# A 32-image, four-layer kernel: the steps ahead of the first image and behind the last one, laid out as streams by the planner

## The chip, the cores and the metric

One core of one Trainium2 chip runs the whole program. The metric is the device time of one execution in microseconds (us). Five instruction queues are in play: TensorE (PE in the rows, PEld its weight loads), VectorE (DVE), ScalarE (ACT), GpSimd (POOL), and SyncE (SP), which issues all transfers. Each queue runs its instructions in the order in which they are written, and waits on semaphores where an instruction needs what another engine makes.

## The reference, cut to what matters

The input is 32 images of 128 channels by 32x32 tokens. Four residual layers follow each other, each on a group-normalised copy of x (`_gn`, 32 groups).

```
x = x + conv3x3(gn(x)) + bias                 # layer 0
x = x + mamba4(gn(x))                         # layer 1: 1x1, batch norm, relu, state-space scan in 4 directions, 1x1, batch norm, relu
x = x + coordinate_mamba(gn(x))               # layer 2: two short scans over row and column means, gates, x * out1
x = x + quantum(gn(x))                        # layer 3: 4 angles a token, a fixed 4-qubit circuit of 2 layers, back to 128 channels
```

Layer 1 holds most of the work: in each direction a recurrence `h = exp(dt*A)*h + (dt*u)*B`, `y = sum_n h*C` with 256 channels and 16 states over 1024 tokens. Some things depend on the weights alone and are made once: the input projection times the four taps of the short convolution, `exp(A_log)` negated, the batch norms' scale and shift, the out projection times the 1x1 that follows it, and the circuit's unitary, as products of gate matrices.

## The kernel before, in words

Channels lie on the 128 partitions. An image's layer 1 is cut into 128 units (`UNITS`): 4 directions times 2 halves of the channels times 16 states. A unit is a decay (ACT, L1102), an input (POOL L912, or a spread on PE and a product on DVE, L1415 and L1392), a scan (DVE L1403), a product with C for two units at once (POOL L929) and a sum (PE L1430). Beside the units of an image run side steps, such as matmuls, activations and small vector operations. They are the rest of this image's layer 1, the first two layers' start for the next image (`front`, `operands`, `timestep`) and the layers 1 to 3 of the image before (`mix`, `back`).

The order of side steps against units is set ahead by a planner, `lay`. It is given streams, that is lists of steps (name, engine, PSUM bank, what it comes after). Within a stream each step waits for the one before it. Streams run beside each other, and at each point the planner gives an engine the ready step with the earliest due time, by the costs of `SIDE_COST`. Two PSUM banks, the halves of the tile `work`, are handed out to groups of steps that name the same bank. There are three plans: `first`, `mid` (used for 30 images, three to a turn of a hardware loop, so ten turns) and `last`.

Two stretches have no units beside them. The list `before` is what comes ahead of the first image's first unit: `setup()` (what is made from the weights), `setup2()` (the circuit's last products) and `begin = front() + operands(0) + timestep(0, 0)` for image 0. The list `finish` is `mix() + back(False)` for the last image, behind its last unit. Both are not planned: `in_turn` makes one line of them, in which each step waits for the one written before it, whatever its engine.

```
in_turn = lambda steps: [(0, name, e, second(bank), [steps[i - 1][0]] if i else ["start"])
                         for i, (name, e, bank, _) in enumerate(steps)]
before, finish = in_turn(lead + lead2 + begin), in_turn(mix() + back(False))
```

Names and lines that return below, for the stretch ahead of the first unit:
- `small_bf16` (DVE L1126), `fuse` (DVE L1130, 8 steps), `diag` (L1134), `a_exp` (ACT L955), `a_neg`, `a_neg2` (DVE L1136, L1138), the `bn_` steps (DVE L1145 to L1155, `bn_rstd` on POOL L871).
- `mixw` (PE L1415, `work<-wk,c_rows`) and `mixw_copy` (DVE L1158), four times.
- The circuit: `q_` steps (DVE), `q_sin` (ACT L959), `gate` (DVE L1184), `kron` (DVE L1352 to L1365), four DMAs (SP L789, L790), `m1`, `tt`, `blocks`, `postw` (PE L1415, `work<-c_rows`), `blocks_mask` (DVE L1197), `postw_mask` (DVE L1203, 8 steps).
- `front`: `moment` (ACT L966), `group_mean` (PE), `group_neg` (ACT L969), `group_eps` (DVE L1206), `group_rstd` (POOL L873), `norm` (ACT L977), `conv0` (PE, `work<-padded,wk`), `keep0`, `add0` (ACT L1025), the second norm, `nin` (PE), `h1` (ACT L980).
- `operands(0)`: `conv_in` (PE, `work<-h_new,fused`), `silu` (ACT L984), `xproj` (PE, `work<-u_conv,wk`), `part`, `dt_cb_rows` (ACT L995, L991), `rest` (PE). `timestep(0, 0)`: `dt_proj` (PE, `work<-stack,smallw`), `dt_abs`, `dt_relu`, `dt_exp`, `dt_ln` (ACT), `dt_add` (PE, `work<-du,wk`), `dt_copy` (ACT L1014), `dt_u` (DVE L1209), for each half of the tokens.
- SP stores the B and C rows (L795) and then fills the rings `b_rows` and `c_rows` (L808, L814). The matrices of the set-up share their memory with `c_rows`, so these loads wait until the set-up has read them.

In `finish`, layer 2's small scans run four times, for m and h in 0, 1. `dta2` (POOL L879), `decay2` (ACT L1050), `start2` (DVE L1252), `spread2` (PE), `input2` (DVE L1254), `scan2` (DVE L1256), a second `spread2`, `prod2` (L1258), `ysum2` (L1260). `du2` is POOL L875.

Of the kernel before, what the change touches and what calls it, by code (L numbers as in the profile page):

```python
# [33 lines left out]
IMAGES, P, SIDE = 32, 128, 32  # L34
# [25 lines left out]
NQ = 4  # L60
# [182 lines left out]
def setup():  # L243
    s = [(("zero",), "G"), (("small_bf16",), "D")]
    s += [(("fuse", f, k), "D") for f in range(2) for k in range(TAPS)]
    s += [(("diag", h), "D") for h in range(HALVES)]
    s += [(("a_exp",), "A"), (("a_exp2",), "A"), (("a_neg",), "D"), (("a_neg2",), "D")]
    for b in ("bn1", "bn2", "bn"):
        s += [(("bn_eps", b), "D"), (("bn_rstd", b), "G"), (("bn_scale", b), "D"), (("bn_ms", b), "D"),
              (("bn_shift", b), "D")]  # L250
    s += [(("bn_bias",), "D"), (("bn_bias2",), "D")]
    for f in range(2):
        for h in range(HALVES):
            s += [(("mixw", f, h), "P"), (("mixw_copy", f, h), "D")]
    s += [((k,), "D") for k in ("q_sum", "q_diff", "q_quarter", "q_up", "q_down", "q_frac")]
    s += [(("q_sin",), "A")]
    s += [(("gate", k), "D") for k in range(8)] + [(("gate_negs",), "D")]
    for n in range(3):
        s += [(("kron", n, 0), "D"), (("kron", n, 1), "D"), (("kron", n, 2), "D")]
    return [step(*x) for x in s]  # L260


def setup2():

    s = [(("m1",), "P"), (("m1_copy",), "D"), (("q_neg",), "D"), (("tt",), "P"), (("tt_copy",), "D"),
         (("blocks",), "P"), (("blocks_mask", 0), "D"), (("blocks_mask", 1), "D"), (("postw",), "P")]
    s += [(("postw_mask", j), "D") for j in range(CH)]
    return [step(*x) for x in s]

# [10 lines left out]
             "result": .75, "group_rstd": .55, "take": 1.2, "du2": .7, "dterm2": .7, "dadd2": .7, "yz2": .7}  # L280
# [142 lines left out]
def lay(streams, kind, pace, soon_within=SOON, shifts=()):  # L423
# [3 lines left out]
    programs = unit_programs(kind)  # L427
# [15 lines left out]
    free, at = dict(dict.fromkeys("PADG", 0.) if kind == "first" else LAG), dict.fromkeys("PADG", 0)  # L443
# [68 lines left out]

def image_plan(first, last):

    kind = "first" if first else "last" if last else "mid"

    def held_back(steps, *after):
        (name, e, bank, more), *rest = steps
        return [step(name, e, bank, (*more, *after))] + rest
# [42 lines left out]
    if plan is None:  # L562
        raise ValueError("the steps do not fit")
# [1158 lines left out]
```

## Time and profile before

| what | value |
|---|---|
| median of 3 runs | 14399.69 us (14397.65 to 14402.41) |
| the profiled execution, its own time | 14395.42 us |
| its span, first to last instruction | 14393.6 us |
| instructions | 192290 |
| busy: POOL, DVE, PE, ACT | 95%, 91%, 87%, 68% |
| mean granted clock of TensorE | 0.913 of full |
| first decay of image 0 (first unit) | at 140.43 us of the span |
| last unit's sum done, `take` on DVE | at 14248.59 us |

The page gives busy shares of the whole span. Nearly all of it is the 32 images' units, on which the change has no instruction. What the change moves lies in the first 140 us and the last 145 us, and those are read in the timeline: each line there is the start, the duration, the engine, the source line, the operation and its tiles, a count where several were merged, and in square brackets how long the engine had been idle and what ended that.

### The profile page before, as it was taken

The numbers are of one execution on the slowest core, as the hardware profiler recorded it, in microseconds if no ns is written. First come the engines' busy times: TensorE is split into PE (matmuls) and PEld (weight loads), VectorE is DVE, ScalarE is ACT, GpSimd is POOL, SyncE is SP. The second block draws the span as 40 slices with busy tenths as digits, with TensorE's granted clock in tenths as the row PEclk, the third lists the DMA queues.
The fourth block names the chain that finished last, engine by engine and source line by source line (L and its number), as shares of the span: only waits on it lengthen the run. The fifth ranks groups of instructions, "written<-read, shape, count | busy, mean of one in ns | idle before, by whom it ended". The sixth has DMA issues, their size and how long they took to land.

```text
span 14393.6 us, 192290 instructions
## 1 busy us (share of the span) xinstructions
PE 12580.1 (87%) x60956; PEld 7931.6 (55%) x60956; DVE 13058.6 (91%) x8941; ACT 9857.1 (68%) x12122; POOL 13616.6 (95%) x4234
## 2 busy tenths in 40 slices
PE   6888888888888888888888888888888988888886
PEld 3555555555555555555555555555555555555554
DVE  6999999999999999999999999999999999999995
ACT  4676766767767667677677676776776766767764
POOL 6999999999999999999999999999999999999995
PEclk8999999989999998999899999989998999999997
DMA  4666656656566556566566665656665556656553
GB/s 167 238 224 227 226 225 233 230 221 224 224 229 231 223 222 230 222 233 230 218 226 226 231 229 223 226 223 226 235 225 225 223 225 229 231 223 226 221 225 120
DMA packets 582417, 3200.81 MB, mean 222 GB/s; under 512 B 65874, under 2 KB 65882, under 8 KB 319074
## 3 DMA queue, kind: packets, MB, share of 16 engines
q1 hardware_dynamic: 581346, 3187.71, 59.0%
q8 instruction: 528, 8.65, 0.2%
q14 instruction: 543, 4.45, 0.1%
HBM read 3124.53 MB, written 46.14 MB: 220 GB/s over the span
## 4 chain that ended last, share of the span: by engine, by line
POOL 64%; issue 26%; PE 7%; DVE 2%; ACT 1%; POOLq 1%; DMA 0%; DVEq 0%; SPq 0%; ACTq 0%
POOL ring L929 44%; POOL ring L912 19%; PE work L1415 4%; PE y_acc L1430 2%; DVE ring L1403 1%; POOL yz L879 1%; PE slot L1415 0%; POOL gn L873 0%; POOLq L927 0%; DVE slot L1392 0%; PE y_acc L1415 0%; ACT du L1004 0%; ACT work L1006 0%; ACT L945 0%; ACT du L1009 0%
## 5 line engine op out<-in xcount | busy, mean ns | idle before, releaser
L929 POOL TENSOR_TENSOR ring<-ring,c_rows 128x2048 f32<-128x2048 f32 x2048 | 9291.8, 4542 | 425.9 <-DVE ring L1403 421.8
L1403 DVE TENSOR_TENSOR_SCAN ring<-ring,slot 128x1024 f32<-128x1024 f32 x2304 | 5265.0, 2285 | 237.5 <-ACT ring L1102 1.9
L1430 PEld LDWEIGHTS y_acc<-wk,ring 128*128 128x128 f32 x32768 | 4169.5, 153 | 1819.9 <-issue 920.2
L1430 PE MATMUL y_acc<-wk,ring 128*128 128x128 f32 x32768 | 4712.0, 294 | 369.2 <-POOL ring L929 254.7
L912 POOL TENSOR_TENSOR ring<-du,b_rows 128x1024 f32<-128x1024 f32 x1792 | 4248.6, 2372 | 74.1 <-DVE du L1209 67.9
L1403 DVE TENSOR_TENSOR_SCAN ring<-slot,ring 128x1024 f32<-128x1024 f32 x1792 | 4069.3, 2271 | 143.2 <-POOL ring L912 74.9
L1102 ACT ACTIVATE slot<-dt,a_neg 128x1024 f32<-128x1024 f32 x1792 | 1998.7, 1115 | 1593.1 <-DVE ring L1403 1584.4
L1392 DVE TENSOR_TENSOR slot<-du,slot 128x1024 f32<-128x1024 f32 x2304 | 2789.0, 1211 | 155.2 <-PE slot L1415 103.4
L1102 ACT ACTIVATE ring<-dt,a_neg 128x1024 f32<-128x1024 f32 x2304 | 2593.3, 1138 | 56.8 <-PE y_acc L1430 24.9
L1415 PE MATMUL slot<-stack,sel 96*128 96x512 bf16 x4608 | 1510.8, 412 | 816.8 <-DVE ring L1403 756.6
L1415 PE MATMUL work<-h_new,fused 128*128 128x512 f32 x4096 | 2045.6, 609 | 111.1 <-ACT yz L1020 43.0
L945 ACT ACT_TABLE_LOAD x1142 | 1465.2, 1283 | 20.1
L1415 PEld LDWEIGHTS slot<-stack,sel 96*128 96x128 bf16 x4608 | 364.9, 102 | 1952.8 <-DVE ring L1403 1471.4
L1415 PEld LDWEIGHTS work<-h_new,fused 128*128 128x128 f32 x4096 | 711.9, 193 | 724.5 <-issue 498.7
L1415 PE MATMUL work<-padded,wk 128*128 128x512 f32 (+1 forms) x1792 | 992.9, 646 | 65.2 <-ACT stack L995 31.8
L1415 PE MATMUL work<-du,wk 128*128 128x512 f32 x1024 | 626.0, 697 | 79.0 <-ACT du L1012 78.9
L1014 ACT ACTIVATE dt<-work 128x512 f32<-128x512 f32 x512 | 305.0, 596 | 569.3 <-PE work L1415 564.8
L1415 PE MATMUL work<-stack,smallw 8*128 8x512 f32 x1024 | 619.7, 686 | 76.5 <-DVE du L1209 44.4
L1209 DVE TENSOR_TENSOR du<-work,u_conv 128x512 f32<-128x512 f32 x512 | 345.4, 675 | 354.5 <-ACT dt L1014 354.2
L995 ACT ACTIVATE stack<-work 32x512 bf16<-32x512 f32 x768 | 449.9, 586 | 244.5 <-PE work L1415 229.5
L1004 ACT ACTIVATE du<-work,wk 128x512 f32<-128x512 f32 x512 | 350.4, 684 | 312.2 <-PE work L1415 302.8
L1415 PE MATMUL work<-u_conv,wk 128*128 128x512 f32 x1024 | 555.9, 647 | 7.5 <-ACT stack L995 2.9
(173 smaller groups left out, 10096.1 us busy)
## 6 DMA issues: line engine op xcount, KB each, us to landing
c_rows<-cb_rows_scratch SPq DMA_DIRECT2D x2048, 1024.0 KB, 4.7
b_rows<-cb_rows_scratch SPq DMA_DIRECT2D x1792, 512.0 KB, 5.5
x_next<-in_x SPq DMA_DIRECT2D x32, 512.0 KB, 5.5
x_new_scratch<-x_next SPq DMA_DIRECT2D x32, 512.0 KB, 6.6
h_old<-h_new SPq DMA_DIRECT2D x32, 512.0 KB, 3.4
x_old<-x_new_scratch SPq DMA_DIRECT2D x32, 512.0 KB, 6.6
out<-x_old SPq DMA_DIRECT2D x32, 512.0 KB, 2.9
cb_rows_scratch<-stack SPq DMA_DIRECT2D x128, 96.0 KB
```

Of the source, the lines that this page charges most:

```text
L912: pool.tensor_tensor(ring[:, u % RING, :], du[:, h, :], b_rows[:, j % B_BUFS, :], ALU.mult).then_inc(pool_input, 1)
L929: pool.tensor_tensor(pair, pair, c_rows[:, k % CB_BUFS, :, :], ALU.mult).then_inc(prod_ready, 1)
L945: act.preload_act_table_set(name)
L995: ins = act.activation(half(stack[r, d % 2, :], c), w[r, :], ACT.Copy)
L1004: ins = act.activation(half(du[:, h, :], c), w, ACT.Abs, bias=kc("dt_b", h, h + 1))
L1014: ins = act.activation(half(dt[:, name[2], :], name[3]), w, ACT.Copy)
L1102: act.activation(slot, dt[:, h, :], ACT.Exp, scale=a_neg[:, h * NST + n:h * NST + n + 1]).then_inc(decay_ready, 1)
L1209: ins = dve.tensor_tensor(half(du[:, h, :], c), w, half(u_conv[:, d % 2, h, :], c), MUL)
L1392: dve.tensor_tensor(operand[u % 2], du[:, h, :], operand[u % 2], MUL).then_inc(input_ready, 1)
L1403: dve.tensor_tensor_scan(slot, a, b, 0.0, MUL, ADD).then_inc(scan_done, 1)
L1415: return pe.matmul(out_ap, w, x, start=start, stop=stop, skip_group_check=True)
L1430: ins = pe.matmul(chunk(out_t, j), chunk(x, j), kc("ident"), is_transpose=True, start=start and j % (BANK // P) == 0, stop=stop, skip_grou ...
```

## The change

`setup()` and `setup2()` become `set_up()`, which returns six streams: `zero`, the weights, the decays, the batch norms' scales, the mixes and the circuit. `begin_plan` lays them by the planner beside `front() + operands(0)` and `timestep(0, 0)`, which is a stream of its own. The kind is "begin", which has no units. `finish_plan` lays `mix() + back()` beside a stream of the four `dta2`, `decay2`, `start2`. The plans of the images are laid from the same steps and costs as before. The set-up's matmuls and copies use the bank that the planner gives (`w`) instead of the start of `work`. Where the line of steps had given them for free, waits are written: ACT and PE wait for the seven weight transfers, SP for the last readers of the shared memory.

```diff
-def setup():
-    s = [(("zero",), "G"), (("small_bf16",), "D")]
...
-def setup2():
...
+def set_up():
+
+    weights = [step(("small_bf16",), "D")] + [step(("fuse", f, k), "D") for f in range(2) for k in range(TAPS)]
+    weights += [step(("diag", h), "D") for h in range(HALVES)]
+    decays = [step(("a_exp",), "A"), step(("a_exp2",), "A"), step(("a_neg",), "D"), step(("a_neg2",), "D")]
+    scales = []
     for b in ("bn1", "bn2", "bn"):
...
+    circuit += [step(("m1",), "P", "m1", [("h1", 1)]), step(("m1_copy",), "D", "m1"), step(("q_neg",), "D"),
...
+    return [[step(("zero",), "G")], weights, decays, scales, mixes, circuit]
...
-             "result": .75, "group_rstd": .55, "take": 1.2, "du2": .7, "dterm2": .7, "dadd2": .7, "yz2": .7}
+             "result": .75, "group_rstd": .55, "take": 1.2, "du2": .7, "zero": 2.5, "fuse": .43, "kron": 1.5, "gate": .17, "bn_rstd": .55, "m1": 2., "postw_mask": .35, "dterm2": .7, "dadd2": .7, "yz2": .7}
...
-    programs = unit_programs(kind)
+    programs = unit_programs(kind) if kind in ("first", "mid", "last") else dict.fromkeys("PADG", [])
...
+def best_plan(streams, kind, paces):
+    plan, length = min((lay(streams, kind, pace) for pace in paces), key=lambda x: x[1])
...
+def begin_plan():
+
+    f, o, t = front(), operands(0), timestep(0, 0)
+    h1, silu = ([x[0] for x in f].index(("nin", 0)), 0)
+    f = held_back(f[:h1], ("zero",)) + held_back(f[h1:], ("bn_shift", "bn1"))
+    o = held_back(o, ("fuse", 1, TAPS - 1))
+    t = held_back(t, ("a_neg2",), ("diag", HALVES - 1))
+    return best_plan([f + o, t] + set_up(), "begin", PACES)
+
+
+def finish_plan():
+
+    decays = [x for m in range(2) for h in range(HALVES) for x in decays2(m, h)]
+    return best_plan([mix() + back(), decays], "finish", PACES)
...
-            sp.wait_ge(*done(NONE, before_n[before[lead2_at - 1][1]]))
+            sp.wait_ge(*done(NONE, before_n[("kron", 2, 2)]))
...
-            sp.wait_ge(*done(NONE, before_n[before[begin_at - 1][1]]))
+            for last_use in (("postw_mask", CH - 1), ("mixw_copy", 1, HALVES - 1), ("fuse", 1, TAPS - 1)):
+                sp.wait_ge(*done(NONE, before_n[last_use]))
...
+            act.wait_ge(weights_in, 16 * 7)
...
-                    ins = dve.tensor_scalar(mixw[:, f, h, :], work[:, 0:P], 0.25, None, MUL)
+                    ins = dve.tensor_scalar(mixw[:, f, h, :], w[:, 0:P], 0.25, None, MUL)
...
+            pe.wait_ge(weights_in, 16 * 7)
```

How it moves instructions is shown at three places. The first is PE's queue from its start. In it `wk,c_rows` is `mixw`, `c_rows` is the circuit, `gn,wk` is `group_mean`, `padded,wk` is `conv0`, `h_new,wk` is `nin`, and `h_new,fused` is `conv_in`. Before:

```order
L1415 MATMUL work<-wk,c_rows 128x128 x4
L1415 MATMUL work<-c_rows 16x16 x8
L1415 MATMUL work<-c_rows 128x32
L1415 MATMUL work<-c_rows 128x128
L1415 MATMUL work<-gn,wk 128x2
L1415 MATMUL work<-padded,wk 128x512 x9
```

And now, from `nin` on (before it one `mixw` stands ahead of `group_mean`, one behind the second `conv0` of the first half, one ahead of the last `conv0`, one behind `keep0`):

```order
L1427 MATMUL work<-h_new,wk 128x512 x2
L1427 MATMUL work<-h_new,fused 128x512
L1427 MATMUL work<-c_rows 16x16 x4
L1427 MATMUL work<-h_new,fused 128x512 x2
L1427 MATMUL work<-c_rows 16x16 x4
L1427 MATMUL work<-h_new,fused 128x512
L1427 MATMUL work<-c_rows 128x32
L1427 MATMUL work<-h_new,fused 128x512 x4
L1427 MATMUL work<-c_rows 128x128
L1427 MATMUL work<-h_new,fused 128x512 x8
```

The circuit's matmuls, which stood ahead of everything of the image, now stand between the `conv_in` of image 0.

The second place is DVE's queue from its start, where `gn` is the first group norm's `group_eps`, for which the front waits. Now:

```order
L1157 TENSOR_SCALAR bnw<-wk 128x1
L1138 CAST negsel<-wk 96x96
L1139 TENSOR_SCALAR sel<-wk 96x96
L1142 SCALAR_TENSOR_TENSOR fused<-c_rows 128x256 x5
L1159 TENSOR_TENSOR bnw<-bnw,wk 128x1
L1161 TENSOR_TENSOR bnw<-bnw,wk 128x1
L1163 TENSOR_TENSOR bnw<-wk,bnw 128x1
L1142 SCALAR_TENSOR_TENSOR fused<-c_rows 128x256 x3
L1146 TENSOR_SCALAR diag_d<-wk 128x128
L1148 TENSOR_SCALAR a_neg<-a_neg 128x32
L1218 TENSOR_SCALAR gn<-work,gn 128x1
```

Before, `group_eps` stood behind the last `postw_mask`, with all of the set-up ahead of it. Now the second `diag`, `a_neg2`, the scales of the other two batch norms, the mixes' copies and the whole circuit stand behind it.

The third place is DVE's queue in the finish, at the first of the four small scans (`MEMSET yz` is `start2`). Before:

```order
L1252 MEMSET yz 128x16
L1254 TENSOR_TENSOR work<-m,work 128x512
L1256 SCALAR_TENSOR_TENSOR yz<-yz,work 128x512
L1258 TENSOR_TENSOR work<-yz,work 128x512
L1260 TENSOR_REDUCE m<-work 128x32
L1252 MEMSET yz 128x16
```

And now:

```order
L1266 TENSOR_TENSOR work<-m,work 128x512
L1264 MEMSET yz 128x16
L1268 SCALAR_TENSOR_TENSOR yz<-yz,work 128x512
L1264 MEMSET yz 128x16
L1270 TENSOR_TENSOR work<-yz,work 128x512
L1272 TENSOR_REDUCE m<-work 128x32
L1264 MEMSET yz 128x16
L1266 TENSOR_TENSOR work<-m,work 128x512
```

`start2`, the end of a decay's chain, now runs up to two scans ahead of the scan that uses it.

## Rows read from the trace of the kernel before

**Rows 1.** The page, part 1: busy us, share of the span, instructions.

```profile
PE 12580.1 (87%) x60956; PEld 7931.6 (55%) x60956; DVE 13058.6 (91%) x8941; ACT 9857.1 (68%) x12122; POOL 13616.6 (95%) x4234
```

**Rows 2.** Timeline of SP: the load of the next image, once an image.

```profile
583.45 0.36 SPq L831 DMA_DIRECT2D x_next<-in_x  x1
...
1902.11 0.35 SPq L831 DMA_DIRECT2D x_next<-in_x  x1
...
4548.20 0.35 SPq L831 DMA_DIRECT2D x_next<-in_x  x1
...
5872.56 0.35 SPq L831 DMA_DIRECT2D x_next<-in_x  x1
```

**Rows 3.** Timeline, 13 to 52 us: the set-up.

```profile
13.43 3.64 DVE L1130 SCALAR_TENSOR_TENSOR fused<-c_rows 128x256 f32<-128x256 f32 x8
...
23.26 0.79 PE L1415 MATMUL work<-wk,c_rows 128*128 128x128 f32 x2 [23.26 <-DVE bnw L1155]
...
29.55 0.24 ACT L959 ACTIVATE c_rows<-c_rows 1x48 f32<-1x48 f32 x1 [9.99 <-DVE c_rows L1175]
...
41.42 0.63 SPq L789 DMA_DIRECT2D c_rows<-c_rows  x1
...
45.21 0.37 PE L1415 MATMUL work<-c_rows 16*16 16x16 f32 x8 [17.62 <-DMA c_rows<-c_rows]
...
47.41 0.61 DVE L1197 TENSOR_TENSOR unitary<-wk,work 128x128 f32<-128x128 f32 x2 [0.72 <-PE work L1415]
...
48.91 3.05 DVE L1203 TENSOR_SCALAR postw<-work,wk 128x128 f32<-128x128 f32 x8 [0.89 <-PE work L1415]
51.99 1.06 ACT L966 ACTIVATE padded<-x_next 128x1024 f32<-128x1024 f32 x1 [22.20 <-DVE postw L1203]
```

**Rows 4.** DMA issues, 0 to 60 us: tile, count, KB, us from issue to landing.

```profile
x_next<-in_x SPq DMA_DIRECT2D x1, 512.0 KB, 10.5
```

**Rows 5.** Timeline, 3 to 110 us: image 0's load, front and operands.

```profile
3.71 0.33 SPq L783 DMA_DIRECT2D x_next<-in_x  x1
...
55.27 0.22 DVE L1206 TENSOR_SCALAR gn<-work,gn 128x1 f32<-128x1 f32 x1 [3.31 <-ACT gn L970]
...
57.77 10.81 PE L1415 MATMUL work<-padded,wk 128*128 128x512 f32 x18 [2.81 <-ACT padded L977]
...
70.22 7.99 PE L1415 MATMUL work<-padded,wk 128*128 128x512 f32 x18 [0.78 <-ACT x_next L1025]
...
91.29 8.57 PE L1415 MATMUL work<-h_new,fused 128*128 128x512 f32 x16 [0.87 <-ACT h_new L980]
...
109.99 1.98 PE L1415 MATMUL work<-u_conv,wk 128*128 128x512 f32 x4 [1.50 <-ACT u_conv L984]
```

**Rows 6.** Timeline, 109 to 141 us: xproj, the steps of dt, the first decay.

```profile
112.01 0.59 ACT L995 ACTIVATE stack<-work 32x512 bf16<-32x512 f32 x1 [2.07 <-PE work L1415]
...
115.45 3.78 PE L1415 MATMUL work<-u_conv,wk 128*128 128x512 f32 x4 [0.68 <-ACT stack L995]
...
121.27 0.33 SPq L795 DMA_DIRECT2D cb_rows_scratch<-stack  x1
...
123.19 2.07 PE L1415 MATMUL work<-stack,smallw 8*128 8x512 f32 x2 [0.68 <-ACT stack L995]
...
140.43 1.15 ACT L1102 ACTIVATE ring<-dt,a_neg 128x1024 f32<-128x1024 f32 x1
```

**Rows 7.** Windows: stretch, length, busy us of PE, PEld, DVE, ACT, POOL, granted clock, DMA share, GB/s.

```profile
116.00:123.00 7.00, 4.54 (x6) 0.97 (x4) 0.00 (x0) 2.21 (x4) 0.00 (x0) 0.50 0.06 14
```

**Rows 8.** Timeline of the finish: dta2, spread2 and ysum2 of the first scan, spread2 of the second.

```profile
14306.41 1.04 POOL L879 TENSOR_TENSOR yz<-m,a_neg 128x512 f32<-128x512 f32 x1
...
14308.32 2.07 PE L1415 MATMUL work<-padded,wk 40*128 40x512 f32 x2 [5.75 <-DVE yz L1252]
...
14315.27 0.69 DVE L1260 TENSOR_REDUCE m<-work 128x32 f32<-128x512 f32 x1
...
14317.95 2.07 PE L1415 MATMUL work<-padded,wk 40*128 40x512 f32 x2 [3.45 <-DVE yz L1252]
```

More of the change, by code:

```diff
@@ L252, in setup @@
     for f in range(2):
         for h in range(HALVES):
[L254 to L260, printed above, removed]
-def setup2():
[L265 to L268, printed above, removed]
+            b = ("mixw", f, h)
@@ new lines, in set_up @@
+            mixes += [step(("mixw", f, h), "P", b), step(("mixw_copy", f, h), "D", b)]
+    circuit = [step((k,), "D") for k in ("q_sum", "q_diff", "q_quarter", "q_up", "q_down", "q_frac")]
+    circuit += [step(("q_sin",), "A")]
+    circuit += [step(("gate", k), "D") for k in range(8)] + [step(("gate_negs",), "D")]
+    circuit += [step(("kron", n, i), "D") for n in range(3) for i in range(3)]
+    circuit += [step(("m1",), "P", "m1", [("h1", 1)]), step(("m1_copy",), "D", "m1"), step(("q_neg",), "D"),
+                step(("tt",), "P", "tt"), step(("tt_copy",), "D", "tt"),
+                step(("blocks",), "P", "blocks"), step(("blocks_mask", 0), "D", "blocks"), step(("blocks_mask", 1), "D", "blocks"),
+                step(("postw",), "P", "postw")] + [step(("postw_mask", j), "D", "postw") for j in range(CH)]
@@ L559, in image_plan @@
     streams += [takes]
-    plans = [lay(streams, kind, PACE, WITHIN, SHIFTS)] if kind == "mid" else [lay(streams, kind, pace) for pace in PACES]
-    plan, length = min(plans, key=lambda x: x[1])
-    if plan is None:
-        raise ValueError("the steps do not fit")
-    return plan
+    return lay(streams, kind, PACE, WITHIN, SHIFTS)[0] if kind == "mid" else best_plan(streams, kind, PACES)
 def four_layers(nc, images, x_in, keep, once, small, dtw, conv_wt, preb_row, qw, out):
@@ L570, in four_layers @@
     SC, small_w = columns(SMALL)
-    lead = setup()
-    lead2 = setup2()
-    begin = front() + operands(0) + timestep(0, 0)
     plans = {"first": image_plan(True, images == 1), "mid": image_plan(False, False),
              "last": image_plan(False, True)}
-    second = lambda bank: bank[-1] if isinstance(bank, tuple) and bank[0] in ("u", "z") else 0
-    in_turn = lambda steps: [(0, name, e, second(bank), [steps[i - 1][0]] if i else ["start"])
-                             for i, (name, e, bank, _) in enumerate(steps)]
-    before, finish = in_turn(lead + lead2 + begin), in_turn(mix() + back(False))
-    lead2_at, begin_at = len(lead), len(lead) + len(lead2)
+    before, finish = begin_plan(), finish_plan()
     def count(steps, e):
```

47 lines of the change are left out of this document (24 added, 23 removed).

## The prediction, made before the changed kernel ran

> **What bounds the kernel now.** I first read the page. POOL is busy for 95% of the span [rows 1]: in the images' units it sets the pace, and the change puts no instruction there. So I looked at what stands ahead of the first unit and behind the last one.
>
> The timeline of the start shows one chain. DVE works through the weights from 13.43 [rows 3], ACT waits 22.20 us for DVE's last `postw_mask`, and only then, at 51.99, takes the first moment of an image. That image was issued at 3.71 and took 10.5 us to land, so it was there at 14.2 [rows 4, 5]. From 51.99 the chain goes through the norms, the 3x3, `nin`, the taps and xproj to the first decay at 140.43 [rows 5, 6]. In the finish each of the four small scans waits for its own decay chain (POOL, ACT, DVE) before PE may spread B [rows 8].
>
> **The sum, ahead of the first unit.**
>
> 1. *The front no longer waits for the set-up.* It starts with the image's landing, at 14.3, instead of 51.99: 37.7 us less. ACT now waits for the weights itself, which are in by then, since DVE works on them before 13.43 [rows 3].
>
> 2. *The first `group_eps` stands behind DVE's weights.* It would be ready 55.27 - 51.99 = 3.28 us after the moment begins [rows 3, 5], so at 17.6. Ahead of it on DVE stand `small_bf16`, the eight `fuse` (3.64, ending at 17.07 before [rows 3]), now one `bn_` scale's four steps, one `diag` and one sign flip. Six small steps at about 0.22 (the row of `group_eps` is that size [rows 5]) end near 18.4. The front is late by 0.8.
>
> 3. *Four `mixw` on PE.* A pair of such matmuls takes 0.79 [rows 3]. The first runs while PE is idle, the last during `add0`. The two between `conv0` cost 0.4 each, 0.8 together. The one ahead of the last `conv0` waits for `mixw_copy`, which stands on DVE behind the `kron` chain. `q_sin` follows the first norm and a table load, at about 22.2, and the chain from `q_sin` to its end takes 41.42 - 29.55 = 11.9 [rows 3], so DVE is free at 34.1 and the copy is done near 34.8. PE wants it at about 41: `conv0` starts at 14.3 + (57.77 - 51.99) + 0.8 = 20.9, the first half takes 12.45 to the start of the second and the extra `mixw`, and eight of the nine taps follow in 7.1 [rows 3, 5]. The cover is 6 us.
>
> 4. *The circuit between the `conv_in`.* Its matrices' four DMAs are issued from 34 on, `m1` stands at about 56, so they cost nothing. `m1` and `tt` are 0.37 each [rows 3]. `blocks` is two matmuls to 128 rows, no more than a `mixw` pair's 0.79, and less at full clock. Then the next `conv_in` uses the same bank and waits for both masks (0.61 and a hop [rows 3]). Together 1.9. `postw` falls where PE waited 1.50 for the silus anyway (the same wait stands before xproj [rows 5]). Its eight masks take 3.05 [rows 3], and the `conv_in` that needs their bank comes four `conv_in` later, half of the 8.57 or a little under [rows 5]. I cost it at nothing, with about half a us of cover. If that cover goes, up to 1 us comes back.
>
> 5. *The first time step beside xproj's.* Before, from xproj's start to the first decay took 140.43 - 109.99 = 30.4 us, on PE and ACT in turn [rows 5, 6]. I laid the new order out by hand with the durations of the slow rows: xproj 1.98 for the first and 3.78 for the second, `dt_proj` and `dt_add` 2.07, ACT's steps 0.59 [rows 6] or up to 0.1 more, each hop 0.04. `dt_proj` of half 0 starts at 3.7 from xproj's start, the second xproj at 7.2, `dt_add` ends at 14.4, `dt_proj` of half 1 starts at 15.9 and its `dt_copy` ends at 23.4. That is 7.0 less. SP stores the rows at 12.9 from xproj's start instead of 11.3, and the first product of POOL comes sooner behind it; the loads had 19 us before the first unit [rows 6] and now some 10. The first B row needs only the first half megabyte of the burst, so I cost this at nothing. Were the first rows late, 1 to 3 us would come back.
>
> Sum: -37.7 + 0.8 + 0.8 + 1.9 - 7.0 = -41.2. The first decay comes at about 99.2.
>
> **The sum, in the finish.** PE's first spread waits only for `du2`, and can start where `dta2` did, at 14306.4 instead of 14308.32: 1.91 less [rows 8]. Each later one can start behind the scan before, at 14315.27 + 0.69 + 0.05 = 14316.0 instead of 14317.95: 1.94 less, three times. The decay chain itself, 1.91 long, now starts at `prod2` and has `ysum2` (0.69) and a spread (2.07) to hide behind, so 0.8 us is left over. Together 7.7 less. The rest of the finish stays one line.
>
> All: -48.9. The profiled execution took 14395.42, so 14346.5 by its own time. The median of the runs stands 4.3 above that execution, which gives **14351 us**.
>
> **Two rules of the Trainium skill.** *SBUF, State Buffer*, section on the two sides of SBUF, says that DVE and GpSimd share a port pair as an exclusive lock, so a GpSimd operation would wait for a DVE step in a two-port mode. The second `diag` is issued right after `group_eps`, beside `group_rstd`; half of the 0.61 of the two masks, as a kin [rows 3], would make the sum 48.6 instead of 48.9. The finish's `dta2` runs beside DVE steps with one operand in PSUM, where the rule asks for nothing.
>
> **The rivals.**
>
> *A. The clock stays up in the dt stage.* Before, TensorE's granted clock was 0.50 (its lower level, 1.2 GHz) from 116 to 123 with PE busy for 4.54 of 7 us [rows 7], and xproj's second pair took 3.78 where the first took 1.98 [rows 5, 6]. With the time step beside it PE has more to do there. At full clock `dt_proj` and `dt_add` halve to 1.1 and the second xproj takes 1.98; ACT then leads, and my layout gives 18.3 instead of 23.4. Time: 14346. For it: more PE work in the gap. Against: each piece still waits for ACT's 0.6 steps. *TensorE: Matmul & The Clock Gate*, Part 1, says that the throttled state is the default and that activity releases it, which is this rival's direction; in this trace the stretch stayed at the lower level [rows 7].
>
> *B. The front gets caught behind DVE or POOL.* Every queue is in order, and DVE now carries `kron` amid the front. If the first `bn_rstd` on POOL, which ran only at 19 before and is now wanted at 13.3, or the `kron` chain runs late, `group_eps` or the `mixw` of step 3 and then all of PE wait. Once 6 us of cover are used, each further us costs one. With the covers of steps 4 and 5 gone too, 5 to 8 us come back: 14358.
>
> *C. The loop answers to its start.* The turns of three images are not equally long: 1902.11 - 583.45 = 1318.7, later 5872.56 - 4548.20 = 1324.4 [rows 2]. Something in the units settles differently by where it starts. If the shifted start kept the short turns, the eight or nine later turns would each save up to 5.7, some 45 us: 14306.
>
> *D. The other side.* The same mechanism, the turn's length in the loop of ten turns, could settle longer. To be slower than before by 0.2%, the 49 us must be lost and 29 more, so 78 us over ten turns, 7.8 a turn: turns of 1332. At that the time is 14430. Against it: no turn looked at is over 1324.4 to speak of, and the three runs, whose starts differ, lie within 4.8 us.
>
> *E. The change does not start the front.* ACT's first moment still waits for something of the set-up (the order shows only `zero` and the image). Then only steps 5 and the finish pay: about 14385.
>
> **Chances.** Forecast 0.66, A 0.17, B 0.09, C 0.03, D 0.02, E 0.03. The forecast's own unknowns are step 4 and 5's covers (0 to +4) and the settling of the loop (about 5 either way, the spread of the runs). The range that holds the time 8 times in 10 takes in A and B: 14339 to 14364. About 0.2% (29 us) is what a measurement of this kernel can tell from no change. Faster by more than that: forecast, A, B and C, 0.95 less a little for their tails, 0.94. Within it: E and a tail, 0.04. Slower: 0.02.
>
> **What would show it.** In the changed trace: the first ACT moment at 14 to 15; `group_eps` at 18 to 19; `conv0` at 21; `conv_in` at 55; the first xproj near 76; the first decay at 97 to 101 (94 if A); POOL's first input 0.8 behind it without a wait for a DMA. In the finish, the four first spreads 7.7 apart instead of 9.6, and no wait for `start2`. From the first decay to the finish's first `dta2` should take 14306.41 - 140.43 = 14166 us as before [rows 6, 8], within 5 us. The prediction is wrong if that stretch differs by more, if the first decay comes after 103, or if the front still starts behind a set-up step.

## The result, and the profile after

| what | before | after |
|---|---|---|
| median | 14397.65 us (14385.32 to 14402.41, 5 runs) | 14325.38 us (14321.95 to 14333.61, 5 runs) |
| profiled execution | 14395.42 us | 14325.38 us |
| its span | 14393.6 us | 14323.6 us |
| TensorE's mean granted clock | 0.913 | 0.917 |

The ratio is 0.9953, with a 95% interval of 0.994 to 0.9966. The time lies 25.6 us below the forecast of 14351, and below the range. I split the two profiled spans at two instructions that both kernels have, the first decay and the last image's `du2`. With rows of before [rows 6] and `du2` at 14305.87 (its row is below), this is where the 70.0 us lie:

| stretch | before | after | difference | forecast |
|---|---|---|---|---|
| start to first decay | 140.43 | 95.92 | -44.5 | -41.2 |
| first decay to `du2` (all units, and the start of the finish) | 14165.44 | 14144.11 | -21.3 | 0, within 5 |
| `du2` to the end | 87.73 | 83.57 | -4.2 | -7.7 |

The timeline of the changed kernel's start. Each line is start, duration, engine, source line, operation, tiles, count, and the idle time ahead with what ended it:

```profile
14.22 1.06 ACT L978 ACTIVATE padded<-x_next 128x1024 f32<-128x1024 f32 x1 [0.64 <-DMA x_next<-in_x]
...
17.79 0.21 DVE L1218 TENSOR_SCALAR gn<-work,gn 128x1 f32<-128x1 f32 x1
17.92 0.27 DVE L1146 TENSOR_SCALAR diag_d<-wk 128x128 f32<-128x128 f32 x1
18.08 0.63 POOL L884 TENSOR_TENSOR gn<-gn,neghalf 128x1 f32<-128x1 f32 x1 [4.16 <-DVE gn L1218]
...
20.37 3.49 PE L1427 MATMUL work<-padded,wk 128*128 128x512 f32 x4 [3.18 <-ACT padded L989]
...
23.69 0.38 PE L1427 MATMUL work<-wk,c_rows 128*128 128x128 f32 x2
23.91 6.18 PE L1427 MATMUL work<-padded,wk 128*128 128x512 f32 x14
...
31.73 7.14 PE L1427 MATMUL work<-padded,wk 128*128 128x512 f32 x16 [0.78 <-ACT x_next L1037]
...
53.37 2.05 PE L1427 MATMUL work<-h_new,fused 128*128 128x512 f32 x2 [0.96 <-ACT h_new L992]
...
59.86 0.40 PE L1427 MATMUL work<-c_rows 16*128 16x32 f32 x2
...
60.30 0.61 DVE L1209 TENSOR_TENSOR unitary<-wk,work 128x128 f32<-128x128 f32 x2 [1.21 <-PE work L1427]
60.96 3.70 PE L1427 MATMUL work<-h_new,fused 128*128 128x512 f32 x8 [0.70 <-DVE unitary L1209]
...
66.03 3.06 DVE L1215 TENSOR_SCALAR postw<-work,wk 128x128 f32<-128x128 f32 x8 [5.12 <-PE work L1427]
66.16 7.14 PE L1427 MATMUL work<-h_new,fused 128*128 128x512 f32 x16 [0.17 <-ACT u_conv L996]
...
74.80 1.99 PE L1427 MATMUL work<-u_conv,wk 128*128 128x512 f32 x4 [1.50 <-ACT u_conv L996]
78.55 1.12 PE L1427 MATMUL work<-stack,smallw 8*128 8x512 f32 x2 [0.68 <-ACT stack L1003]
81.06 3.42 PE L1427 MATMUL work<-u_conv,wk 128*128 128x512 f32 x4 [1.39 <-ACT stack L1007]
85.67 1.13 PE L1427 MATMUL work<-du,wk 128*128 128x512 f32 x2
88.35 2.04 PE L1427 MATMUL work<-stack,smallw 8*128 8x512 f32 x2 [1.03 <-DVE du L1221]
93.18 2.08 PE L1427 MATMUL work<-du,wk 128*128 128x512 f32 x2 [2.79 <-ACT du L1024]
95.92 1.15 ACT L1114 ACTIVATE ring<-dt,a_neg 128x1024 f32<-128x1024 f32 x1
96.69 2.35 POOL L923 TENSOR_TENSOR ring<-du,b_rows 128x1024 f32<-128x1024 f32 x1 [51.01 <-DVE du L1221]
```

ACT's first moment now waits for the image's DMA and for nothing else. The `conv_in` at 60.96 is the one place where PE waits for the circuit (0.70). The eight masks at 66.03 run beside 7.14 us of matmuls in which PE never waits for them. POOL's first input waits for `du`, not for the B rows. The granted clock of the last stretch, by windows (the last three columns are clock, DMA share and GB/s):

```profile
75.00:80.00 5.00, 3.32 (x8) 0.99 (x7) 0.00 (x0) 2.05 (x4) 0.00 (x0) 1.00 0.00 0
80.00:85.00 5.00, 3.42 (x4) 0.96 (x4) 0.00 (x0) 4.04 (x6) 0.00 (x0) 0.66 0.00 0
85.00:90.00 5.00, 3.60 (x6) 1.02 (x6) 0.69 (x1) 2.98 (x6) 0.00 (x0) 0.83 0.24 62
90.00:100.00 10.00, 6.52 (x9) 1.71 (x9) 3.56 (x3) 7.25 (x10) 3.31 (x2) 0.50 1.02 387
```

It stays up for the first half's `dt_proj` (1.12) and `dt_add` (1.13) and is at its lower level for those of the second half (2.04, 2.08).

The finish, before:

```profile
14305.87 0.45 POOL L875 TENSOR_TENSOR m<-m 128x128 f32<-128x128 f32 x1 [30.90 <-DVE m L1244]
...
14348.42 0.22 DVE L1262 TENSOR_TENSOR s<-work,s 128x64 f32<-128x64 f32 x1 [3.56 <-PE work L1415]
...
14359.70 1.13 PE L1415 MATMUL work<-x_old,wk 128*128 128x512 f32 x2 [0.79 <-DVE work L1274]
```

and after:

```profile
14240.03 0.45 POOL L886 TENSOR_TENSOR m<-m 128x128 f32<-128x128 f32 x1 [30.90 <-DVE m L1256]
...
14240.53 2.07 PE L1427 MATMUL work<-padded,wk 40*128 40x512 f32 x2 [3.82 <-POOL m L886]
...
14248.32 2.07 PE L1427 MATMUL work<-padded,wk 40*128 40x512 f32 x2 [1.51 <-DVE m L1272]
...
14274.91 0.23 DVE L1274 TENSOR_TENSOR s<-work,s 128x64 f32<-128x64 f32 x1 [3.55 <-PE work L1427]
...
14286.48 2.08 PE L1427 MATMUL work<-x_old,wk 128*128 128x512 f32 x2 [0.79 <-DVE work L1286]
```

From `du2` to the step behind the four scans (`s<-work,s`) it was 42.55 and is 34.88 us, 7.67 less. Behind that step 3.5 us come back: the last matmul pair shown takes 2.08 where it took 1.13. Windows of that part, before and after:

```profile
14350.00:14370.00 20.00, 9.52 (x20) 3.88 (x19) 4.57 (x7) 4.82 (x11) 0.55 (x1) 0.76 0.00 0
```

```profile
14280.00:14300.00 20.00, 12.29 (x14) 3.85 (x14) 3.40 (x5) 3.72 (x8) 0.00 (x0) 0.50 0.00 0
```

The clock was 0.76 in the one and 0.50 in the other. This loss is not fixed to the new finish. In the 20 profiled runs of this study the planned finish takes from `du2` to the end 78.9 to 79.0 us (e7, e8, e17) or 83.5 to 83.6 (the others), and the finish in line 87.7 to 87.8 or 90.2 to 90.9 (e1, e9, e16, e18), with the same instructions. In e8 (below) the same part has the clock of before:

```profile
14307.00:14327.00 20.00, 10.00 (x22) 4.34 (x22) 3.41 (x5) 6.54 (x11) 0.55 (x1) 0.76 0.00 0
```

What no term of the sum holds is the 21 us of the units' stretch. The load of the next image, once an image, has 29 intervals from the first in the loop to the last. Before, it goes from 583.45 [rows 2] to

```profile
13373.85 0.35 SPq L831 DMA_DIRECT2D x_next<-in_x  x1
```

and after:

```profile
535.89 0.36 SPq L842 DMA_DIRECT2D x_next<-in_x  x1
...
13313.56 0.35 SPq L842 DMA_DIRECT2D x_next<-in_x  x1
```

The 29 intervals take 12790.40 and 12777.67 us: 12.7 less in the loop, where the change has no instruction. The rest of the 21 lies in the first image and the last two (2.4 of it from the last `take` to `du2`, where the mean clock was 0.62 before and is 0.66). The operations themselves do not differ: the larger group of scans takes 2285 ns before and 2286 after. They stand closer together, and not evenly. Three loads in a row in the changed kernel:

```profile
6268.56 0.35 SPq L842 DMA_DIRECT2D x_next<-in_x  x1
...
6705.42 0.35 SPq L842 DMA_DIRECT2D x_next<-in_x  x1
...
7148.83 0.35 SPq L842 DMA_DIRECT2D x_next<-in_x  x1
```

These are 436.9 and 443.4 us. In every kernel the intervals cluster near 436.5, 440.4 and 444 to 445; the kernels differ in how many take which. Under 438 us took 3 of the 29 in the kernel before and 5 in the changed one (and below, 0 in e8 and 11 in e11).

### The profile page after: what moved, and what is told of

It is laid out like the page before. It is cut to its first block, busy times and chain, and to the rows that moved or that the text cites. A ratio compares the mean times of both kernels' runs of the same rounds, so it can differ in the third digit from the quotient of the medians.

```text
span 14323.6 us, 192314 instructions
## 1 busy us (share of the span) xinstructions
PE 12528.0 (87%) x60956; PEld 7908.0 (55%) x60956; DVE 13059.0 (91%) x8941; ACT 9857.6 (69%) x12122; POOL 13616.3 (95%) x4234
## 4 chain that ended last, share of the span: by engine, by line
POOL 65%; issue 26%; PE 5%; DVE 2%; ACT 1%; POOLq 1%; DMA 0%; DVEq 0%; SPq 0%; ACTq 0%
POOL ring L940 44%; POOL ring L923 20%; PE work L1427 3%; PE y_acc L1442 2%; DVE ring L1415 1%; POOL yz L890 1%; PE slot L1427 0%; DVE slot L1404 0%; POOL gn L884 0%; POOLq L938 0%; PE y_acc L1427 0%; DVE du L1221 0%; POOLq L922 0%; ACT du L1016 0%; POOLq L937 0%
## 5 line engine op out<-in xcount | busy, mean ns | idle before, releaser
L1415 DVE TENSOR_TENSOR_SCAN ring<-ring,slot 128x1024 f32<-128x1024 f32 x2304 | 5266.1, 2286 | 243.0 <-ACT slot L1114 4.7
L1415 DVE TENSOR_TENSOR_SCAN ring<-slot,ring 128x1024 f32<-128x1024 f32 x1792 | 4070.6, 2272 | 148.5 <-POOL ring L923 78.9
```

Source lines behind the costliest of these rows:

```text
L1415: dve.tensor_tensor_scan(slot, a, b, 0.0, MUL, ADD).then_inc(scan_done, 1)
```

## The experiments

Four theories for the units' stretch were tested. **S**, the start: the turns are short since the loop starts sooner (rival C). **Q**, the finish: its order gives the time. **P**, the place of the code of PE, POOL and SP, whose counts of instructions ahead of the loop changed (1556 to 1564, 250 to 253, 157 to 158). **V**, the place of VectorE's: 508 instructions stand ahead of its loop before the change and 507 after. These counts are read from the built programs; ACT's is 414 in both. "Stretch" below is from the first decay to `du2` in the profiled run.

**The finish in line, the start by the planner.**

```diff
-    before, finish = begin_plan(), finish_plan()
+    line = [(0, name, e, 0, [s[i - 1][0]] if i else ["start"]) for s in [mix() + back(False)]
+            for i, (name, e, bank, _) in enumerate(s)]
+    before, finish = begin_plan(), line
```

> The changed kernel with the finish in one line of steps again. The first decay should stay at 95.9 us, the four small scans of the finish are again 9.6 us apart. Theory S (the stretch of the units, 14144 us from the first decay to du2 of the finish in the changed kernel against 14165 before, depends on when the first unit starts): that stretch stays near 14144 and the time is 14325 + 7.7 = 14333. Rival Q (the stretch is short because of the finish's new order or the place of the code): the stretch goes back to 14165, and the time to 14354.

Measured: 14322.39 us (14318.42 to 14334.45), 0.9954 [0.994, 0.9967] of the kernel before; stretch 14144.2. The changed start without the changed finish has the short stretch. In the profiled run `du2` to the end took 90.3 us, against 83.6 with the planned finish, but the medians of the two (14322.39 and 14325.38, of different sessions) don't show it.

**The front held back**, by 42 activations on ACT whose results nothing uses.

```diff
+                    if name[1] == "0" and i == 0 and isinstance(s, int) and s == 0:
+                        for j in range(42):
+                            act.activation(ring[:, 0, :], x_next[:, :], ACT.Copy).then_inc(delayed, 1)
+                            act.wait_ge(delayed, j + 1)
```

> The changed kernel with 42 more activations of 1.1 us each ahead of the first moment, which start the front some 46 us later, so that the first decay comes at about 141 us as it did before. They compute nothing that is used. Theory S: the stretch of the units goes back towards 14165, and the time is 14325 + 46 + 21 = 14392. Rival (the stretch is short for a reason that lies in the changed program and not in its start): it stays at 14144, and the time is 14325 + 46 = 14371.

Measured: 14369.99 us (14358.17 to 14374.84), 0.9983 [0.9974, 0.9992]. The first decay came at 142.4, later than before, and the stretch was still 14147.1. That ends S: the short stretch doesn't hang on the early start. It doesn't hang on the place of ACT's code either, which stands 42 instructions later here.

**The first time step in line with the front.**

```diff
-    return best_plan([f + o, t] + set_up(), "begin", PACES)
+    return best_plan([f + o + t] + set_up(), "begin", PACES)
```

> The changed kernel with timestep(0, 0) behind operands(0) in one stream instead of beside it. From the first xproj to the first decay I expect 30 us as before instead of 21.1, so the first decay at 105. With the units' stretch as in the changed kernel the time is 14325 + 9 = 14334; with the stretch of before, 14355. If the short stretch comes from the state in which the first units find the rings of rows (loads behind the first decay), it is this kernel that changes it.

Measured: 14338.88 us (14328.24 to 14342.8), 0.9961 [0.9948, 0.9975]; first decay at 107.7, 11.7 later. From xproj's start (76.91) to the first decay it took 30.75 us, as before (30.4), against 21.1 in the changed kernel. So step 5's gain is that of the time step's own stream, in full.

**The finish by the planner, the start in line.**

```diff
-    before, finish = in_turn(lead + lead2 + begin), in_turn(mix() + back(False))
+    before, finish = in_turn(lead + lead2 + begin), finish_plan()
```

> The kernel before with the finish planned and nothing else. First decay at 140.4 us. The finish's four small scans give 7.7 us back. If the stretch of the units is that of before (29 loads of images in the loop 12790 us apart), the time is 14391 - 7.7 + up to 3 for a slower clock behind the scans = 14383 to 14386. If the planned finish were what shortens the units, the loop's loads would be 12777 apart and the time 14365 to 14370.

Measured: 14375.9 us (14368.45 to 14384.43), 0.9994 [0.9985, 1.0003], not clear of noise; stretch 14158.5, and 83.6 from `du2` to the end, as in the changed kernel. Q falls with e1: the order of the finish is worth its 4 us in this profile (87.7 to 83.6) and doesn't give the short stretch.

**The kernel before with the places of PE, POOL and SP of the changed one; the changed one with eight more on PE and one on DVE.** Waits for the weights, which are in by then, are put at the head of a queue. Two such waits share an instruction or ride on the next one, so the 15 waits below make 8 instructions:

```diff
+            for _ in range(15):
+                pe.wait_ge(weights_in, 16 * 7)
```

> The kernel before with waits added that are already fulfilled (8 more instructions on PE, 3 on POOL, 1 on SP ahead of the first image), so that the loop's code stands on these three queues where it stands in the changed kernel. No work moves, the first decay stays at 140.4. Theory P (the place of the loop's code in memory sets how the units settle): the loads in the loop come 12777 apart instead of 12790, and the time falls by some 15 to 20, to 14372 to 14376. Rival (the units are short because of what the front does): nothing changes, 14391.

> The changed kernel with 8 more instructions on PE and 1 on DVE ahead of the first image, fulfilled waits as in the run before. Theory P: the loop's code is moved again, and the stretch may leave 12777, towards 12790; the time would be 14325 to 14343. Rival: it stays at 12777 and 14325.

Measured: e6 14390.27 us (14378.15 to 14396.1), 1.0001 [0.9992, 1.001], stretch 14157.4. e7 14332.91 us (14329.93 to 14337.87), stretch 14159.3. P falls for the three engines. In e7 the stretch became long, and it had moved DVE's code too.

**One instruction on DVE**, in both kernels, and PE's eight alone. e9 moves the sign flip `a_neg2` from DVE to ACT, as the diff shows; e8 and e11 add an instruction of waits at the head of DVE's queue (2 and 3 waits), e10 adds 16 waits on PE.

```diff
-    s += [(("a_exp",), "A"), (("a_exp2",), "A"), (("a_neg",), "D"), (("a_neg2",), "D")]
+    s += [(("a_exp",), "A"), (("a_exp2",), "A"), (("a_neg",), "D"), (("a_neg2",), "A")]
```

> The changed kernel with one fulfilled wait more on DVE ahead of the first image, so 508 instructions there instead of 507, as in the kernel before. Theory V (what sets the loop's pace is where DVE's code of the loop stands; so far the kernels with 508 had loads 12784 to 12790 apart, those with 507 had 12777): the loads go to 12784 or more and the time from 14325 to 14332 or more. Rival (PE's place, or the front's work): 12777 and 14325.

> The kernel before with the sign flip a_neg2 done by ACT instead of DVE: 507 instructions on DVE ahead of the first image as in the changed kernel, one more on ACT, and the same result. Theory V: the loop's loads come 12777 apart, and the time falls by some 10, from 14388 to 14378 or less. Rival: 12785 to 12790, no change.

> The changed kernel with 8 fulfilled waits more on PE and nothing on DVE. Theory V: 12777 and 14325 as in the changed kernel. Rival (it was PE's place that changed e7): 12784 and 14333.

> The kernel before with one instruction more on DVE, 509. Theory V with an even and odd place: 12777 as with 507. With 507 as something singular: 12785 to 12790. The time: 14378 or 14388.

| run | DVE's count ahead | median us (range) | first decay | stretch |
|---|---|---|---|---|
| e8, changed | 508 | 14347.39 (14336.48 to 14348.28) | 97.3 | 14169.7 |
| e10, changed, PE + 8 | 507 | 14326.72 (14323.71 to 14329.36) | 97.5 | 14144.2 |
| kernel before | 508 | 14397.51 (14382.94 to 14401.77) | 140.4 | 14165.4 |
| e9, before, `a_neg2` on ACT | 507 | 14376.94 (14366.67 to 14389.96) | 140.5 | 14149.6 |
| e11, before | 509 | 14368.76 (14357.8 to 14386.88) | 141.0 | 14138.2 |

V holds. One instruction less or more on DVE takes 21 and 29 us from the kernel before (ratios 0.9988 [0.9979, 0.9997] and 0.9983 [0.9974, 0.9992]) and one more adds 21 to the changed one (e8 against e10). e9 also puts one instruction on ACT, but ACT's 42 of e3 left the stretch short, and e8 and e11 touch DVE alone. The medians of one place move from session to session: the kernel before had 14386.55 beside e7 and 14397.51 here, and e7, whose DVE stands at 508 like e8's, had 14332.91. So medians are best compared within one session. The first decay and `du2` of e8, to be set beside those of the changed kernel:

```profile
97.33 1.15 ACT L1114 ACTIVATE ring<-dt,a_neg 128x1024 f32<-128x1024 f32 x1
...
14267.02 0.45 POOL L886 TENSOR_TENSOR m<-m 128x128 f32<-128x128 f32 x1 [30.91 <-DVE m L1256]
```

**Odd or even?** 507 and 509 were short, 508 long. Two more near them, and at the end of the study two farther off:

> The changed kernel with three waits for the weights at the head of VectorE's queue, so that 509 of its instructions stand ahead of the loop where the changed kernel has 507, the kernel before and the changed one with one more 508. If an odd number is what gives the short units, this is as fast as the changed kernel or faster by what the kernel before gained from 508 to 509 over 508 to 507 (some 8 us): 14315 to 14328, the 29 loads of the loop 12760 to 12781 apart, granted clock 0.916 to 0.918. If each step away from the kernel before's number is a case of its own, it can lie anywhere, and above all near 14347, with 12784 or more.

> The kernel before with four waits at the head of VectorE's queue: 510 of its instructions ahead of the loop, an even number like its own 508. If even and odd tell the long units from the short ones, it is within 8 us of the kernel before, the 29 loads 12784 or more apart, granted clock 0.912 to 0.914. If 508 alone is the slow place, or if more instructions ahead make the units shorter step by step, it stays at 14370 or below, with 12781 or less.

> The kernel before with waits at the head of VectorE's queue, so that 524 of its instructions stand ahead of the loop: an even number far from 508. If even and odd places tell the long stretch of units from the short one, it takes 14155 us or more from the first decay to du2 and lies within 12 us of the kernel before. If only the places next to 508 behave so, or each place is a case of its own, it may be as short as 14150 and 20 us faster.

> The same with one instruction more, 525. If odd places are the short ones: 14151 us or less from the first decay to du2, and 15 to 30 us faster than the kernel before. If each place is a case of its own, it may be as long as 14155 or more.

| run | DVE's count ahead | median us (range) | ratio | stretch |
|---|---|---|---|---|
| e12, changed | 509 | 14322.38 (14307.53 to 14325.78) | 0.9947 [0.9934, 0.9961] | 14140.9 |
| e13, before | 510 | 14386.45 (14381.47 to 14397.18) | 0.9995 [0.9986, 1.0004] | 14158.7 |
| e18, before | 524 | 14393.31 (14387.06 to 14404.3) | 1.0003 [0.9994, 1.0012] | 14158.4 |
| e19, before | 525 | 14390.37 (14378.87 to 14399.67) | 0.9998 [0.9989, 1.0007] | 14155.4 |

507 to 509 and 524 fitted. e13 fitted in part: its stretch is long, but its median is 10 us under the 14396.76 that the kernel before had beside it. e19 did not fit: 525 is odd, its stretch is not short, and its median is 1 us under the kernel before. Odd and even is no rule, only what 507 to 510 happen to show. By the 29 intervals of the loop, the measure of the expectations up to e17, e19 is even short. Its loads:

```profile
585.55 0.36 SPq L831 DMA_DIRECT2D x_next<-in_x  x1
...
13365.91 0.35 SPq L831 DMA_DIRECT2D x_next<-in_x  x1
```

That is 12780.4, where e9, counted as short, has 12780.6 and the other long runs 12783.9 or more. So one profiled execution can't place a kernel that lies between. e12 and e1 are the fastest kernels of the study by their medians, 3 us under the changed one, which is within the runs' spread.

**The loop's beginning, its body, or the turn's length?** The shifts above move both the place to which the loop jumps back and every instruction in it. One wait inside DVE's loop, at its head (`head` is 1 for DVE and 0 for the others) or at its end, was to tell them apart:

```diff
                 with eng.Fori(0, (images - 2) // turns) as t:
+                    for _ in range(head):
+                        eng.wait_ge(weights_in, 16 * 7)
                     for i in range(turns):
                         body("mid", t * turns + 1 + i)
```

> The kernel before, with one wait for the weights at the head of the loop's body on VectorE: the loop still begins behind 508 instructions, its body stands one place later and is one longer. If what counts is where the loop begins (the target of its branch), nothing changes: within 8 us of the kernel before, the 29 loads 12784 or more. If what counts is where the body's instructions stand, it is like the kernel before with 509: 14365 to 14380, 12781 or less.

> The kernel before, with the same wait at the end of the loop's body on VectorE: neither the beginning nor the body moves, only the turn is one instruction longer and the last image's code stands one later. Both theories say no change: within 8 us of the kernel before, 12784 or more. If it falls to 14380 or below, it is the number of instructions in a turn, or chance, that the earlier shifts showed.

> The kernel before with three waits ahead (509) and the one at the head of the loop's body: the loop begins at an odd number, its body stands at an even one again. If the loop's beginning counts, it is short: 14365 to 14380, 12781 or less. If the body's places count, it is as long as the kernel before, 12784 or more.

> The changed kernel (507 ahead of the loop) with the one wait at the head of the loop's body on VectorE. If the loop's beginning counts, it stays at 14318 to 14330, 12781 or less. If the body's places count, it is like the changed kernel with 508: 14335 to 14350, 12784 or more.

| run | loop begins behind | body stands behind | DVE's instructions in a turn | median us (range) | stretch |
|---|---|---|---|---|---|
| kernel before | 508 | 508 | 1850 | 14397.22 (14381.92 to 14401.02) | 14165.4 |
| e14, before | 508 | 509 | 1851 | 14377.64 (14358.08 to 14391.44) | 14147.3 |
| e15, before, wait at the end | 508 | 508 | 1850 | 14399.92 (14392.6 to 14402.73) | 14164.5 |
| e16, before | 509 | 510 | 1851 | 14390.9 (14381.94 to 14397.76) | 14155.4 |
| e17, changed | 507 | 508 | 1851 | 14346.55 (14339.92 to 14348.05) | 14169.7 |

The stretches of all four came out as the body's place has it, with e16 the weakest (its median is 6 us under the kernel before, within noise). e14 is 20 us faster with the loop beginning where it did, and e17 is 21 us slower than the changed kernel's 14325.38 (of another session). That rules out the loop's beginning as the cause. e15 shows less than its expectation says. In the built program its wait rides on the addition that counts the turns, so the turn is no longer than before: its profile page counts 192290 instructions, as in the kernel before, and e14's 192300, one more in each of ten turns. e15 is therefore the kernel before with an idle wait, and it is unchanged. The turn's length is ruled out only as something that works one way, since the longer turn is faster in e14 and slower in e17. The jump at the body's end moves along with the body in all of them, so the two are not told apart. e14's first decay and `du2`:

```profile
140.85 1.15 ACT L1106 ACTIVATE ring<-dt,a_neg 128x1024 f32<-128x1024 f32 x1
...
14288.11 0.46 POOL L879 TENSOR_TENSOR m<-m 128x128 f32<-128x128 f32 x1 [30.90 <-DVE m L1248]
```

What the body's place changes inside the units stays open. VectorE's operations are equally long. Over 3000 to 12000 us POOL is busy for 8672.07 us in the kernel before and for 8683.69 in e14, but for 8684.00 in e16 too, whose stretch is long, so no single window sorts the kernels:

```profile
3000.00:12000.00 9000.00, 7984.17 (x38855) 5036.94 (x38854) 8301.33 (x5605) 6286.88 (x7731) 8672.07 (x2690) 0.92 0.60 226
```

```profile
3000.00:12000.00 9000.00, 7952.26 (x38896) 5023.37 (x38895) 8304.89 (x5607) 6292.89 (x7735) 8683.69 (x2692) 0.92 0.60 227
```

The first is the kernel before, the second e14: 2 more of POOL's operations in the same 9000 us, and 32 us less of busy time on PE for 41 more matmuls. The whole runs show it in the mean clock: 0.913 and 0.918. Which of the two comes first, the closer units or the higher clock, no run here tells, and the clock doesn't sort the kernels either: e18 has 0.917 and a long stretch. Nor does the jump itself. Behind it VectorE stood idle for 3.5 to 5 us with nothing to wait for that the profile shows, nine times over, 40.6 us together in the kernel before and 33.4 in e14, but 33.8 in e15 too, whose stretch is long. One of the nine in the kernel before:

```profile
3199.30 0.69 DVE L1209 TENSOR_TENSOR du<-work,u_conv 128x512 f32<-128x512 f32 x1 [3.50 <-ACT dt L1014]
3205.13 1.23 DVE L1392 TENSOR_TENSOR slot<-du,slot 128x1024 f32<-128x1024 f32 x1 [5.14 <-issue]
```

## Why the prediction missed, step by step

It said 14351, with a range of 14339 to 14364, and it was 14325. Its direction was right. **The step that failed** is the one that the text put last: that the stretch from the first decay to the finish's first `dta2` takes 14166 us as before, within 5 us. It took 21 us less. In the sum this term stands at nothing. I had treated the units as untouched because the change has no instruction there. But the change takes one instruction off DVE's queue ahead of the loop, and so every instruction of the loop's body stands one place earlier. e9 shows the same effect from taking that one instruction off DVE in the kernel before (-21 us), and e8 and e17 take it back from the changed kernel (+21, +21). That DVE's place does it is shown; by what mechanism is not.

The profiled runs add up. The forecast for the profile was 14395.4 - 48.9 = 14346.5, and it took 14325.4, 21.1 less: 21.3 in the units and 3.3 more than forecast at the start, less 3.5 that the finish gave back. The other 4.3 of the 25.6 are the step from the profiled execution to the median, which the prediction took over from the kernel before; here the profiled execution is the median.

With DVE's body at the same place in both kernels, what is left is the change itself:

| DVE's body behind | kernels compared | difference of medians |
|---|---|---|
| 508 | e8 and before | -50.1 us |
| 508 | e17 and before | -50.7 us |
| 508 | e7 and before | -53.6 us |
| 507 | e10 and e9 | -50.2 us |
| 509 | e12 and e11 (different sessions) | -46.4 us |

The sum said -48.9. Its terms:

1. *Front at the image's landing*: forecast -37.7, measured 51.99 - 14.22 = -37.8.
2. *`group_eps` behind DVE's weights*: forecast +0.8. It came 3.57 behind the moment instead of 3.28, +0.3. The small steps on DVE took less than I had given them. `group_rstd` beside the second `diag` took 0.63 instead of 0.55. For the rule of the Trainium skill on a port pair that DVE and GpSimd share (*SBUF — State Buffer*, section on the two sides of SBUF) I had named 0.3 us; the trace has 0.08, in the rule's direction. It is one case, and the same operation takes 0.54 to 0.64 us over its 128 places in this trace.
3. *`mixw` on PE*: forecast +0.8. The two between `conv0` cost 0.22 each (23.69 to 23.91): +0.4. The cover of the other held. The first half of the 3x3 with its `mixw` took 11.36 (20.37 to 31.73) where it took 12.45 without, since more of its matmuls ran at the faster size: the fourteen from 23.91 on take 0.44 each, the four from 20.37 on 0.87. So 1.3 us came in that no step had.
4. *The circuit between the `conv_in`*: forecast +1.9. From the first `conv_in` to xproj it took 21.43 instead of 18.70, +2.7. The circuit's part of it is 1.7: 0.32 and 0.29 for `m1` and `tt`, and 1.10 from `blocks` to the next `conv_in` (59.86 to 60.96). The other 1.0 goes with the clock, which came up later: 0.68 in the first five us before and 0.54 now.

```profile
91.00:96.00 5.00, 4.71 (x8) 2.19 (x9) 0.00 (x0) 0.23 (x1) 0.00 (x0) 0.68 0.01 3
```

```profile
53.00:58.00 5.00, 4.63 (x14) 1.83 (x14) 0.37 (x2) 0.23 (x1) 0.00 (x0) 0.54 0.00 0
```

`postw` cost nothing. Together with 0.35 between the second `add0` and the first `conv_in`, steps 2 to 4 gave +2.58 (60.58 from the moment to xproj instead of 58.00), against +3.5 in the sum.

5. *The time step beside xproj's*: forecast -7.0, measured 21.12 instead of 30.44, -9.3. Rival A came half true: the clock held for the first half of the tokens (1.00, then 0.66 and 0.83) and fell for the second (0.50). The second xproj took 3.42 instead of 3.78. e4 confirms that the time step's own stream gives the gain. By the Trainium skill (*TensorE: Matmul & The Clock Gate*, Part 1) activity releases the throttled state. This trace agrees for the first half: the granted clock was 1.00 from 75 to 80, where the time step's matmuls now stand between those of xproj.
6. *The finish*: forecast -7.7. The four scans gave exactly that (-7.67), and 3.5 us went back behind them, since the clock was 0.50 where it had been 0.76. I had written that the rest of the finish stays one line, and had not asked what clock it would get. In e8 the same finish got 0.76 and kept the whole gain (79.0 from `du2` to the end).

Rival C gave 14306 and was the one to point at the units, but its mechanism, the shifted start, is refuted: e3 starts the units as late as before and keeps the short stretch. B, D and E did not occur: no queue caught the front, the turns weren't longer, and the front waits for nothing of the set-up.

## What to carry to other kernels

Where a kernel's time lies in a long loop that runs close to its bound on several engines, an edit outside the loop can change the loop's pace by shifting its code: here one instruction on one engine was worth 20 to 29 us of 14400 (0.14 to 0.2%), about half of what the change itself gives. An effect of that size should be measured at several places of the code (one or two idle waits more at the head of each queue), before it is put down to the edit. In a prediction, "no instruction there" is a reason for the mean, and the range has to hold what a shift of the loop does. And a stage that is made shorter upstream may meet another clock downstream: the same planned finish took 79.0 or 83.6 us. Give such a stage both lengths in the range. Last, count what was built: a wait that was meant to be an instruction more was none in e15.

## What the runs showed of the hardware that was not expected

- The place of VectorE's loop body moves the units' stretch. It took 14138 to 14150 us behind 507 or 509 instructions (before: e9, e11, e14; changed: the kernel itself, e1, e3, e4, e10, e12) and 14155 to 14170 behind 508, 510, 524 or 525 (before, e5, e6, e13, e15, e16, e18, e19; changed: e7, e8, e17), over 20 profiled runs. The groups don't overlap, but 525 was put into its group after it was measured, the gap of 5.7 us is less than the spread of one kernel's executions (33 us in e14), and by the 29 intervals e19 would lie with the short ones. So the place shifts how often images are short; it doesn't fix the time. The places of PE's, POOL's and SP's code did nothing that shows (e6, e10), nor did ACT's (e3).
- A jump back to the loop's beginning left VectorE idle for some 4 us (33.4 us in e14 and 40.6 in the kernel before, over nine jumps), with no wait that the profile shows.
- The Trainium skill (*Runtime: NRT & Kernel Launch*, section on instruction fetch) says that each sequencer fetches its own instructions in blocks of 256 and that crossing from one to the next is mostly hidden. Shifting the body shifts where those borders fall. Whether that is the cause no row here shows. The pages count the packets of the instruction queues, and q14 has 543 in the kernel before, in e9 and e14 and in the changed kernel alike, so their number doesn't sort the kernels. What was measured is the 20 to 29 us above.
